# A fourth split block in the first pass, second degrees made at once, and convolution steps moved to later slots

## The chip, the cores and the metric

The kernel runs on one core of one Trainium2 chip. A time is the device time of one execution in microseconds (us); the time before is the median of three runs.

The core has five engines with a queue each: TensorE (PE; its weight loads are a row of their own, PEld), VectorE (DVE), ScalarE (ACT), GpSimd (POOL) and SyncE (SP, which issues most DMAs). They work side by side and meet at semaphores.

## The reference

A graph network of four layers with one adjacency matrix `adj` (4096 x 4096, fp32) and node features `x` (4096 x 128). In front of each layer stands `h = relu(layernorm(x))`, and each layer adds to `x`:

```
x += (adj^T @ h) / adj.sum(axis=0)                            # 0: message
A1 = adj + I;  d1 = (A1.sum(1) + 1e-8) ** -0.5
x += relu((d1 * A1 * d1^T) @ h @ W1)                          # 1: first convolution
d2 = where(A1.sum(1) > 0, A1.sum(1) ** -0.5, 0)
x += relu((d2 * A1 * d2^T) @ (h @ W2^T + b2))                 # 2: second convolution
u = h                                                         # 3: three rounds, only v of the last is added
repeat 3:  v = mlp_uv(adj @ u);  u = mlp_vu(adj @ v)
x += v
```

`mlp` is three layers of 128 x 128 with bias and leaky relu. Two sets of degrees are needed, `d1` by the first convolution from its start, `d2` only where the operand of the second convolution is made.

## The kernel before, in words

**Passes.** The matrix is read eight times: pass 0 for the message, then seven passes with the transposed matrix, two for the convolutions and five for the rounds. A pass has four superchunks `s` of 1024 columns, each with 32 pieces `k` of 128 rows (a piece is 128 x 1024 fp32, 512 KB). Pieces come through a ring of ten buffers; two pieces of each superchunk stay on the chip (`kept`).

**Passes 1 to 7.** ScalarE rounds a piece to `hi` (8 buffers, L419), DVE makes the rest `lo` (4 buffers, L671), and TensorE adds three products of 2 x 512 columns (L952, L955, L965): low operand by hi, high by hi, high by lo.

**Pass 0.** Here ScalarE makes `hi` and the row sums (L405). In the first superchunk all eight blocks of 128 columns are gathered: full fp32 matmuls with the piece as the stationary operand and `h0` (128 features and a column of ones) as the moving one (L921). In the other three superchunks the first `SPLIT` blocks are done by split products instead (L928, L930, L933), and the remaining blocks are gathered. For the split blocks DVE adds the piece to a running sum (L661) and makes `lo` (L664), both `SPLIT * 128` columns wide; behind the superchunk `sum_split` makes column sums with a column of ones (L976) and turns the blocks (L980), after ScalarE copied them (L427).

**Slots.** Each engine goes through the pieces in order; the steps of the superchunk before stand in slots, that is, behind the bulk work of piece k on that engine. A table says for each step the slot of the first and of the second half (`slots([(a, b, step), ...])`). So the step of slot 14 on ScalarE stands in its queue behind its own piece 14, wherever TensorE is. The tables have names: `message` and `message_end` (behind pass 0), `conv1`, `conv1_end`, `conv2`, `conv2_end`, and those of the rounds.

**A convolution's steps**, for each half of 512 nodes: ScalarE copies the accumulator (`copy_acc`), TensorE multiplies by the weight or turns (`weigh`, `turn`), ScalarE does relu and scaling (`relu_scaled`), DVE adds to `x` and takes statistics (`add_conv`, `stats_after`, `aggr_after`), GpSimd takes the inverse root (`inv_root`, L840), DVE makes the shift (`shift_after`, L758), ScalarE normalises (`norm_rows`, L443), TensorE turns the rows (`turn_norm`, L1001), ScalarE copies them (`copy_norm`), TensorE multiplies with the next weight (`second`: L1008 or L1015), and in `conv1` DVE adds a bias (`add_bias`) and ScalarE scales with `d2` (`scale_hw`), in `conv2` ScalarE stores (`store_next`). In the last superchunk of a pass `refilled_hi` and `refilled_lo` also make the next operand.

**Degrees.** In the last superchunk of pass 0 DVE makes both degrees for each group of 512 rows (`sum_degrees`, L710 to L714), GpSimd takes the root of both in one operation (`inv_root_degrees`, L861), ScalarE scales the next operand with the first (`weigh_rows`), DVE multiplies the second by a mask (`weigh_degrees`, L722).

**Identities.** In passes 1 and 2 GpSimd adds the identity to the pieces that hold the diagonal (`add_identity`, L882); ScalarE waits for that before it rounds such a piece. GpSimd's queue has first all roots of pass 0, the last one for the eighth group of degrees, and then for each superchunk the identities of its diagonal around the two `inv_root` of the superchunk before.

## Time and profile before

| | us |
|---|---|
| median of three runs (1581.98 to 1582.89) | 1582.75 |
| profiled execution | 1582.47 |
| its span | 1580.7 |
| TensorE busy | 1565.6 |
| VectorE busy | 1334.0 |
| ScalarE busy | 1267.2 |
| GpSimd busy | 124.9 |

The span is the time from the first to the last instruction; the profiled execution's own time is 1.8 us more. Busy times of the engines lie beside each other. A row of a timeline names start, duration, engine, line, operation and shapes, and in brackets how long the engine stood idle before it and what it waited for. The distance of two starts is the pace of an engine; durations of successive instructions can overlap. A busy TensorE may still pause between matmuls, as their ends are modelled.

### The profile page before, as it was taken

The page shows a single profiled execution, that of the slowest core. Times are in us where ns is not written, and L with a number is a line of the kernel's source. Part 1 is how long each engine was busy: PE and PEld are TensorE (multiplying, and loading weights), DVE is VectorE, ACT ScalarE, POOL GpSimd, SP SyncE. Part 2 cuts the span into 40 slices and gives each one's busy share as a digit, 9 for nine tenths or more (in the row PEclk, how much of TensorE's full clock was granted, in tenths as well). Part 3 has the DMA queues.
Part 4 walks back from the last instruction along what each step waited for, and adds up shares of the span by engine and source line. Part 5 has one row for each costly group of instructions (what it writes and reads, how often), then busy time and mean ns, then how long its engine had stood idle before and what let it go on. Part 6 is the DMA issues. An engine that isn't in the chain of part 4 may idle for free.

```text
span 1580.7 us, 22930 instructions
## 1 busy us (share of the span) xinstructions
PE 1565.6 (99%) x7991; PEld 1336.0 (85%) x7991; DVE 1334.0 (84%) x1701; ACT 1267.2 (80%) x1712; POOL 124.9 (8%) x121
## 2 busy tenths in 40 slices
PE   7999999999999999999999999999999999999998
PEld 7999997888888888888888888888888888888886
DVE  5477789898998999888988888888898888988886
ACT  7777788778888888878787778887787877887775
POOL 2200131220311211000000000000000000000000
PEclk9999999999999999999999999999999999999999
DMA  9999899999899999999999999999999999999994
GB/s 367 315 348 314 312 330 385 333 347 353 313 329 322 325 341 334 342 322 330 331 330 330 327 328 321 332 338 322 325 328 328 330 335 321 330 326 326 354 351 136
DMA packets 149589, 518.03 MB, mean 328 GB/s; under 512 B 16208, under 2 KB 24400, under 8 KB 149472
## 3 DMA queue, kind: packets, MB, share of 16 engines
q1 hardware_dynamic: 141072, 512.03, 91.5%
q10 hardware_dynamic: 7920, 3.93, 0.9%
q8 instruction: 63, 1.03, 0.3%
q0 software_dynamic: 480, 0.59, 0.1%
q14 instruction: 54, 0.44, 0.1%
HBM read 514.40 MB, written 2.10 MB: 327 GB/s over the span
## 4 chain that ended last, share of the span: by engine, by line
PE 93%; DVE 2%; ACT 2%; issue 2%; POOL 0%; DMA 0%; DVEq 0%; ACTq 0%; POOLq 0%
PE ps L965 24%; PE ps L952 24%; PE ps L955 24%; PE ps L921 11%; PE ps L1050 2%; DVE lo L671 1%; PE ps L1033 1%; PE ps L1032 1%; PE ps L1031 1%; PE ps L928 1%; PE ps L930 1%; PE ps L933 1%; ACT hi L419 1%; ACT rows L443 1%; PE ps L1015 0%
## 5 line engine op out<-in xcount | busy, mean ns | idle before, releaser
L671 DVE TENSOR_TENSOR lo<-ring,hi 128x1024 fp32r<-128x1024 f32 x840 | 1004.3, 1229 | 139.2 <-ACT hi L419 111.6
L419 ACT ACTIVATE hi<-ring 128x1024 fp32r<-128x1024 f32 x840 | 827.2, 1054 | 26.4 <-DVE xs L793 10.9
L952 PE MATMUL ps<-hi,h_lo 128*128 128x512 f32 x1792 | 560.0, 394 | 0.0
L965 PE MATMUL ps<-lo,h_hi 128*128 128x512 f32 x1792 | 553.5, 390 | 0.8 <-DVE lo L671 0.6
L955 PE MATMUL ps<-hi,h_hi 128*128 128x512 f32 x1792 | 552.5, 390 | 0.0
L965 PEld LDWEIGHTS ps<-lo,h_hi 128*128 128x128 f32 x1792 | 335.2, 188 | 74.1 <-DVE lo L671 4.5
L955 PEld LDWEIGHTS ps<-hi,h_hi 128*128 128x128 f32 x1792 | 336.4, 188 | 70.6
L952 PEld LDWEIGHTS ps<-hi,h_lo 128*128 128x128 f32 x1792 | 330.1, 188 | 63.4 <-issue 0.3
L921 PE MATMUL ps<-kept,ring 128*128 128x129 f32 x1472 | 182.0, 277 | 8.8 <-ACT kept L364 8.8
L510 ACT ACTIVATE rows<-ps,mb 128x512 f32<-128x512 f32 x120 | 82.6, 689 | 133.1 <-PE ps L965 76.0
L921 PEld LDWEIGHTS ps<-kept,ring 128*128 128x128 f32 x1472 | 179.5, 193 | 8.7 <-issue 8.7
L405 ACT ACTIVATE hi<-ring 128x1024 fp32r<-128x1024 f32 x128 | 134.3, 1050 | 33.0 <-DMA ring<-in_adj 31.1
L840 POOL TENSOR_TENSOR rstd<-var_eps,minus_half 128x4 f32<-128x4 f32 x32 | 52.5, 1642 | 397.9 <-DVE var_eps L592 397.9
L664 DVE TENSOR_TENSOR lo<-ring,hi 128x384 fp32r<-128x384 f32 x96 | 53.3, 555 | 34.3 <-PE ps L933 33.9
L671 DVE TENSOR_TENSOR lo<-kept,hi 128x1024 fp32r<-128x1024 f32 x56 | 68.9, 1231 | 9.4 <-ACT hi L419 7.2
L419 ACT ACTIVATE hi<-kept 128x1024 fp32r<-128x1024 f32 x56 | 58.9, 1052 | 0.0
L486 ACT ACTIVATE h_next<-ps 128x512 f32<-128x512 f32 x30 | 17.9, 598 | 45.4 <-PE ps L1050 34.5
L882 POOL TENSOR_TENSOR ring<-ring,ident 128x128 f32<-128x128 f32 x60 | 49.2, 839 | 61.3 <-DMA ring<-in_adj_t 61.1
L510 ACT ACTIVATE rows_hi<-ps,mb 128x512 fp32r<-128x512 f32 x76 | 52.2, 687 | 0.0
L785 DVE TENSOR_TENSOR rows_lo<-rows,rows_hi 128x512 fp32r<-128x512 f32 x76 | 51.9, 683 | 0.0
L928 PE MATMUL ps<-hi,h_lo 128*128 128x384 f32 x96 | 40.6, 423 | 0.0
L576 DVE BATCH_NORM_STATS2 stats<-xs 128x6 f32<-128x128 f32 x128 | 27.7, 277 | 10.5 <-DMA xs<-in_x 10.5
(101 smaller groups left out, 784.9 us busy)
## 6 DMA issues: line engine op xcount, KB each, us to landing
ring<-in_adj_t SPq DMA_DIRECT2D x840, 512.0 KB, 5.3
ring<-in_adj SPq DMA_DIRECT2D x128, 512.0 KB, 5.1
kept<-in_adj_t SPq DMA_DIRECT2D x8, 512.0 KB, 7.3
out<-xs ACTq DMA_DIRECT2D x8, 256.0 KB, 5.3
xs<-in_x ACTq DMA_DIRECT2D x7, 256.0 KB, 10.7
xs<-in_x SPq DMA_DIRECT2D x1, 256.0 KB, 3.4
mw<-in_L_gnn_uv_W POOLq DMA_DIRECT2D x3, 64.0 KB, 5.7
h_next<-in_L_gnn_vu_W POOLq DMA_DIRECT2D x2, 64.0 KB, 5.8
```

What stands on the lines that cost most here:

```text
L405: eng.activation(hi[:, k % HI, :], ring[:, n % RING, :], ACT.Copy, accum_out=row_part[:, k, s:s + 1]).then_inc(row_summed, 1)
L419: eng.activation(hi[:, k % HI, :], piece_source(k, s, G), ACT.Copy).then_inc(hi_ready, 1)
L510: op = eng.activation(to[:, h, :, :].rearrange("p q f -> p (q f)"), acc(s % 2, h) if i == 0 else tail(h), ACT.Prelu, bias=mb[:, b:b + 1], ...
L664: eng.tensor_tensor(lo[:, k % LO, 0:SPLIT_COLS], piece, hi[:, k % HI, 0:SPLIT_COLS].bitcast(F32), ALU.subtract).then_inc(sub_ready, 1)
L671: eng.tensor_tensor(lo[:, k % LO, :], piece_source(k, s, G), hi[:, k % HI, :].bitcast(F32), ALU.subtract).then_inc(lo_ready, 1)
L785: eng.tensor_tensor(rows_lo[:, :, :], rows[:, h, :, :], rows_hi[:, h, :, :].bitcast(F32), ALU.subtract)\
L840: eng.tensor_tensor(to, var_eps[:, h, :], minus_half[:, 0:TH], ALU.pow)\
L921: op = eng.matmul(nodes(s, j), ring[:, n % RING, j * P:(j + 1) * P], h0[:, k, :], start=first and (j % 2 == 0 or s > 0 and j == SPLIT), st ...
L928: eng.matmul(split_acc(s), b[:, k, :], hi[:, k % HI, 0:SPLIT_COLS], start=first, stop=False, skip_group_check=True)
L952: eng.matmul(acc(s % 2, h), b[:, k, :], hi[:, k % HI, h * BANK:(h + 1) * BANK], start=first, stop=False)
L955: eng.matmul(acc(s % 2, h), a[:, k, :], hi[:, k % HI, h * BANK:(h + 1) * BANK], start=False, stop=False)
L965: op = eng.matmul(acc(s % 2, h), a[:, k, :], lo[:, k % LO, h * BANK:(h + 1) * BANK], start=False, stop=last)
```

## The change

`SPLIT` becomes 4 (`TH`), so the split product covers one PSUM bank of 512 columns and four of the eight blocks are gathered; the accumulators are laid out anew. Of the degrees, only the first ones are made in the last superchunk of pass 0. The second ones are made for all rows at once: DVE in slot 22 of `message_end`, GpSimd's root behind the second `inv_root` of that stage, DVE's mask in slot 13 of the first `conv1` stage. GpSimd adds the first identities of pass 1 ahead of the last root of the first degrees, and in the third superchunk of a convolution pass its second `inv_root` stands behind five identities instead of eight. The steps of the convolutions from the shift on go to later slots.

```
-SPLIT = 3
+SPLIT = TH
...
-            at = s % 2 * 4 * BANK + (BANK if s > 0 and j == SPLIT else j * NODE)
+            at = s % 2 * 4 * BANK + j * NODE
...
             def conv(d_inv, *more):
-                return lambda G, s: slots([(3, 4, copy_acc), (6, 14, relu_scaled(d_inv)), (14, 22, norm_rows(True)),
-                                           (17, 25, copy_norm), *more], G, s)
+                return lambda G, s: slots([(3, 4, copy_acc), (6, 14, relu_scaled(d_inv)), (15, 23, norm_rows(True)),
+                                           (19, 27, copy_norm), *more], G, s)
...
-                return lambda G, s: slots([(3, 4, copy_acc), (6, 12, relu_scaled(d_inv)), (13, 18, norm_rows(True)),
-                                           (16, 21, copy_norm), *more], G, s)
+                return lambda G, s: slots([(3, 4, copy_acc), (6, 12, relu_scaled(d_inv)), (14, 19, norm_rows(True)),
+                                           (17, 22, copy_norm), *more], G, s)
...
-                "conv1": conv(d_inv1, (21, 30, scale_hw(False))),
+                "conv1": conv(d_inv1, (23, 30, scale_hw(False))),
-                "conv2": conv(d_inv2, (19, 28, store_next(hw_done, conv_turn, conv_next_ready, 1))),
-                "conv2_end": conv_end(d_inv2, (19, 25, tail_hi(hw_done, conv_turn))),
+                "conv2": conv(d_inv2, (21, 29, store_next(hw_done, conv_turn, conv_next_ready, 1))),
+                "conv2_end": conv_end(d_inv2, (20, 25, tail_hi(hw_done, conv_turn))),
...
-                eng.tensor_scalar(degree[:, part, 0], row_sum[:, part], 1.0, 1e-8, ALU.add, ALU.add)
-                eng.tensor_scalar(degree[:, part, 1], row_sum[:, part], 1.0, 1.2e-38, ALU.add, ALU.max)
-                eng.tensor_scalar(deg_pos[:, part], row_sum[:, part], 1.0, 0.0, ALU.add, ALU.is_gt)\
-                   .then_inc(deg_ready, 1)
+                eng.tensor_scalar(degree[:, part, 0], row_sum[:, part], 1.0, 1e-8, ALU.add, ALU.add).then_inc(deg_ready, 1)
+
+            def second_degrees():
+                eng.wait_ge(deg_summed, HALVES)
+                eng.tensor_scalar(degree[:, :, 1], row_sum[:, :], 1.0, 1.2e-38, ALU.add, ALU.max)
+                eng.tensor_scalar(deg_pos[:, :], row_sum[:, :], 1.0, 0.0, ALU.add, ALU.is_gt).then_inc(second_deg_ready, 1)
...
             def conv(*more):
                 return lambda G, s: slots([(7, 15, add_conv), (8, 16, stats_after), (9, 17, aggr_after),
-                                           (11, 19, shift_after), *more], G, s)
+                                           (12, 20, shift_after), *more], G, s)
...
-                    message((19, 25, end_lo))(G, s), {1: [lambda: weigh_degrees(HALVES - 1)]}),
-                "conv1": conv((19, 28, add_bias)), "conv1_end": conv_end((18, 23, add_bias), (21, 26, end_lo)),
+                    message((19, 25, end_lo))(G, s), {22: [second_degrees]}),
+                "conv1": lambda G, s: joined(conv((21, 28, add_bias))(G, s), {13: [weigh_degrees]} if s == 0 else {}),
+                "conv1_end": conv_end((19, 24, add_bias), (21, 27, end_lo)),
...
-                eng.tensor_tensor(deg_pow[:, part, :].rearrange("p t a -> p (t a)"),
-                                  degree[:, part, :].rearrange("p t a -> p (t a)"), minus_half[:, :], ALU.pow)\
+                eng.tensor_tensor(deg_pow[:, part, 0], degree[:, part, 0], minus_half[:, 0:TH], ALU.pow)\
                    .then_inc(deg_pow_ready, 1)
...
-            for j in range(4, HALVES):
+            for j in range(4, HALVES - 1):
                 inv_root_degrees(j)
...
-                    second = 0 if s == SC - 1 else len(diagonal(s))
+                    second = {2: TH + 1, SC - 1: 0}.get(s, len(diagonal(s)))
                     for k in diagonal(s)[:first]:
                         add_identity(p, k)
+                    if p == 1 and s == 0:
+                        inv_root_degrees(HALVES - 1)
                     inv_root(0, norm_turn(G), rstd[:, 0, :])
                     for k in diagonal(s)[first:second]:
                         add_identity(p, k)
                     inv_root(1, norm_turn(G), rstd[:, 1, :])
+                    if p == 1 and s == 0:
+                        inv_root_second_degrees()
...
             def conv(first, second):
-                return lambda G, s: slots([(2, 10, first), (13, 21, turn_norm), (17, 25, second)], G, s)
+                return lambda G, s: slots([(2, 10, first), (15, 23, turn_norm), (19, 27, second)], G, s)
 
             def conv_end(first, second):
-                return lambda G, s: slots([(2, 8, first), (13, 18, turn_norm), (16, 21, second)], G, s)
+                return lambda G, s: slots([(2, 8, first), (14, 19, turn_norm), (17, 22, second)], G, s)
```

## Rows read from the trace of the kernel before

**Rows 1.** Page, parts 1 (busy us, share, instructions) and 5 (busy, mean ns, idle).

```profile
PE 1565.6 (99%) x7991; PEld 1336.0 (85%) x7991; DVE 1334.0 (84%) x1701; ACT 1267.2 (80%) x1712; POOL 124.9 (8%) x121
...
L671 DVE TENSOR_TENSOR lo<-ring,hi 128x1024 fp32r<-128x1024 f32 x840 | 1004.3, 1229 | 139.2 <-ACT hi L419 111.6
```

**Rows 2.** Windows: PE, PEld, DVE, ACT, POOL busy (instructions), PEclk, DMA share, GB/s.

```profile
68.30:120.70 52.40, 52.40 (x418) 52.40 (x417) 36.42 (x95) 36.51 (x68) 2.58 (x2) 1.00 0.95 338
120.70:174.20 53.50, 53.50 (x428) 53.50 (x427) 37.72 (x97) 39.04 (x73) 2.56 (x2) 1.00 0.93 315
174.20:227.60 53.40, 53.40 (x426) 53.40 (x425) 42.95 (x137) 46.85 (x99) 19.56 (x16) 1.00 0.91 316
227.60:273.60 46.00, 45.89 (x203) 36.55 (x202) 44.13 (x69) 38.97 (x52) 5.91 (x4) 1.00 0.99 378
```

**Rows 3.** Timeline of PE, second split superchunk: start us, us, engine line operation.

```profile
124.02 1.28 PE L921 MATMUL ps<-kept,ring 128*128 128x129 f32 x10
...
125.49 0.33 PE L933 MATMUL ps<-lo,h_hi 128*128 128x384 f32 x1
125.66 0.72 PE L976 MATMUL ps<-ones,h_next 128*128 128x1 f32 x6
...
126.61 0.61 PE L921 MATMUL ps<-kept,ring 128*128 128x129 f32 x4
```

**Rows 4.** The chain that ended last, in order of time: start us, us, what.

```profile
124.18 1.12 PE ps L921 x10
```

**Rows 5.** Timeline of PE, a superchunk without a pause.

```profile
660.37 0.62 PE L952 MATMUL ps<-hi,h_lo 128*128 128x512 f32 x2
...
661.73 0.62 PE L952 MATMUL ps<-hi,h_lo 128*128 128x512 f32 x2
```

**Rows 6.** Timeline of DVE, third split superchunk and the stage behind it.

```profile
196.81 0.16 DVE L713 TENSOR_SCALAR degree<-row_sum 128x4 f32<-128x4 f32 x1
...
196.95 0.55 DVE L661 TENSOR_TENSOR cols<-cols,ring 128x384 f32<-128x384 f32 x1
...
198.68 0.67 DVE L606 TENSOR_TENSOR h_lo<-h_next,h_hi 128x512 fp32r<-128x512 f32 x1
199.27 0.55 DVE L661 TENSOR_TENSOR cols<-cols,ring 128x384 f32<-128x384 f32 x1
...
212.53 0.56 DVE L661 TENSOR_TENSOR cols<-cols,ring 128x384 f32<-128x384 f32 x1 [0.35 <-ACT hi L405]
...
213.57 0.56 DVE L661 TENSOR_TENSOR cols<-cols,ring 128x384 f32<-128x384 f32 x1
...
225.61 1.52 DVE L671 TENSOR_TENSOR lo<-ring,hi 128x1024 fp32r<-128x1024 f32 x1 [3.37 <-ACT hi L419]
```

**Rows 7.** Timelines of POOL and ACT between the passes.

```profile
222.32 1.64 POOL L861 TENSOR_TENSOR deg_pow<-degree,minus_half 128x8 f32<-128x8 f32 x1 [4.30 <-DVE deg_pos L714]
...
224.46 3.90 ACT L419 ACTIVATE hi<-ring 128x1024 fp32r<-128x1024 f32 x4 [3.89 <-issue]
...
275.45 5.94 POOL L882 TENSOR_TENSOR ring<-ring,ident 128x128 f32<-128x128 f32 x4 [20.11 <-DMA ring<-in_adj_t]
```

**Rows 8.** Line L1001: what PE waited for (us, times); PE's timeline there.

```profile
  ACT rows L443: 3.7, 8
...
294.02 0.61 PE L965 MATMUL ps<-lo,h_hi 128*128 128x512 f32 x2
294.93 0.66 PE L1001 MATMUL ps<-ident,rows 128*128 128x128 f32 x4 [0.29 <-ACT rows L443]
...
488.76 0.61 PE L965 MATMUL ps<-lo,h_hi 128*128 128x512 f32 x2
489.73 0.66 PE L1001 MATMUL ps<-ident,rows 128*128 128x128 f32 x4 [0.35 <-ACT rows L443]
```

**Rows 9.** Line L965: durations, first and last start, waits (us, times).

```profile
L965 PE MATMUL ps<-lo,h_hi x1792: 387/389/504, 228.5 to 1570.6; 128*128 128x512 f32 x200
...
  DVE lo L671: 5.1, 13
```

More of the change, by code:

```diff
@@ L191, in build @@
         deg_pow_ready = sem("deg_pow_ready")
+        second_deg_ready = sem("second_deg_ready")
+        second_deg_pow_ready = sem("second_deg_pow_ready")
         weighted = sem("weighted")
@@ L698, in add_message @@
                     xt = xs[:, bass.ds(t0 + q, 1), :].rearrange("p a f -> p (a f)")
-                    split = s > 0 and h == 0 and q < SPLIT
-                    at = block_sum(s, h, q)
+                    split = s > 0 and h == 0
                     op = eng.scalar_tensor_tensor(out=xt, in0=split_turned(s, q) if split else nodes(s, h * TH + q, 0, P),
-                                                  scalar=inv_deg[:, h, at:at + 1],
+                                                  scalar=inv_deg[:, h, q:q + 1],
                                                   in1=xt, op0=ALU.mult, op1=ALU.add)
@@ L711, in sum_degrees, with weigh_degrees @@
                 eng.wait_ge(deg_summed, j + 1)
-                eng.tensor_scalar(degree[:, part, 0], row_sum[:, part], 1.0, 1e-8, ALU.add, ALU.add)
-                eng.tensor_scalar(degree[:, part, 1], row_sum[:, part], 1.0, 1.2e-38, ALU.add, ALU.max)
-                eng.tensor_scalar(deg_pos[:, part], row_sum[:, part], 1.0, 0.0, ALU.add, ALU.is_gt)\
-                   .then_inc(deg_ready, 1)
-            def weigh_degrees(j):
-                part = slice(j * TH, (j + 1) * TH)
-                eng.wait_ge(deg_pow_ready, j + 1)
-                eng.wait_ge(deg_ready, j + 1)
-                eng.tensor_tensor(d_inv2[:, part], deg_pow[:, part, 1], deg_pos[:, part], ALU.mult)
-            def refilled_message(base):
-                steps = {}
-                for j in range(HALVES):
-                    steps[j * TH + 3] = [lambda j=j: sum_degrees(j)]
-                for j in range(HALVES - 1):
-                    steps[j * TH + 6] = [lambda j=j: weigh_degrees(j)]
-                return joined(steps, refilled_lo(base))
+                eng.tensor_scalar(degree[:, part, 0], row_sum[:, part], 1.0, 1e-8, ALU.add, ALU.add).then_inc(deg_ready, 1)
[3 more added lines that the diff above has]
+                eng.tensor_scalar(deg_pos[:, :], row_sum[:, :], 1.0, 0.0, ALU.add, ALU.is_gt).then_inc(second_deg_ready, 1)
+            def weigh_degrees():
+                eng.wait_ge(second_deg_pow_ready, 1)
+                eng.wait_ge(second_deg_ready, 1)
+                eng.tensor_tensor(d_inv2, deg_pow[:, :, 1], deg_pos[:, :], ALU.mult)
+            def refilled_message(base):
+                return joined({j * TH + 3: [lambda j=j: sum_degrees(j)] for j in range(HALVES)}, refilled_lo(base))
             def add_conv(h, G, s):
@@ L921, in gather @@
                         op = eng.matmul(nodes(s, j), ring[:, n % RING, j * P:(j + 1) * P], h0[:, k, :],
-                                        start=first and (j % 2 == 0 or s > 0 and j == SPLIT), stop=last,
+                                        start=first and j % 2 == 0, stop=last,
                                         skip_group_check=True)
```

18 lines of the change are left out of this document (10 added, 8 removed).

## The prediction

> **What bounds the kernel now.** I read the busy table first: TensorE is busy 99% of the span [rows 1], so every TensorE instruction saved is time saved, unless another engine then holds it up. The windows by stage come next [rows 2]: the three later superchunks of the first pass (one split by columns each) take 52.4, 53.5 and 53.4 us, TensorE without a pause and the granted clock at 1.00 (2.4 GHz), and VectorE (DVE) is busy 36.4, 37.7 and 43.0 us in them; in the first convolution superchunk DVE is at 44.1 of 46.0. So TensorE sets the pace, and DVE is the next in line, above all in the third split superchunk and just behind it. The timeline of TensorE then gives prices [rows 3 to 5], and the lines L1001 and L965 tell where TensorE waits in the convolution passes [rows 8, 9].
>
> The sum is made against the profiled execution, 1582.47 us (span 1580.7); the median of the runs is 1582.75, 0.28 above.
>
> **One more split block (the main term).** A piece of the first pass takes 1.64 us (124.02 to 125.66) [rows 3]. It holds five gathers, each two passes in the trace; ten passes take 1.12 us [rows 4], so a gather costs 0.224 us. The split product is three matmuls of 384 columns, 0.17 us from one start to the next (125.49 to 125.66) [rows 3]. At 512 columns a matmul of this type starts every 1.36/6 = 0.227 us [rows 5]. The change takes one gather away (-0.224) and widens three matmuls by about 0.053 each (+0.16): -0.064 us for a piece, 1.576 instead of 1.64, and over 96 pieces **-6.1 us**. Bounds: the widening, from two-decimal starts, is 0.05 to 0.057 each; a gather is at most (1.64 - 3 x 0.17)/5 = 0.226, and 0.208 if the change between the two kinds of matmul makes the three splits 0.6 together. That gives -0.048 to -0.071 a piece, -4.6 to -6.8.
>
> The sums behind each superchunk (sum_split) stand between 125.66 and 126.61: 0.95 us for three blocks [rows 3], 0.32 a block. Three times one block more: **+0.95** (0.7 to 1.3, as the first block may cost more than the others). ScalarE's copy of the split result is wider by a third; it runs three slots ahead of its reader and costs nothing.
>
> The loads must come faster: 524 kB in 1.576 us is 333 GB/s against 338, 315 and 316 now; the next stage moves 378 [rows 2], so I take no cost. Cover gone, the stages would keep their present length.
>
> **DVE in the third split superchunk.** Two DVE operations for a piece grow from 384 to 512 columns. At 384 a pair is repeated every 1.04 us (212.53 to 213.57), a 512-wide one lets the next start after 0.59 and lasts 0.67, a 384-wide one lasts 0.55 [rows 6]. So an operation grows by 0.07 to 0.13; I take 0.13 by the durations, a pair is 1.30. In the third window DVE's 42.95 us are 28 pairs (29.1), 2.0 of the next stage's first operations, and 11.9 of other steps. The change takes the second degrees out: 0.14 for each of eight sums (196.81 to 196.95) and seven short products, 1.6 together. After: 32 x 1.30 + 10.3 = 51.9 us of work against 53.4 - 2.0 + 0.3 = 51.7 us of TensorE. DVE is fully booked, and only its stock ahead of TensorE helps: four lo buffers, so about four periods less its own operation, 5.3 us. The steps crowd between pieces 9 and 25 (some 8.5 of the 10.3): 16 x 1.30 + 8.5 = 29.3 against 25.2, which takes 4.1 of the 4.7 us left at piece 9. It just holds. I put **+0.2** (0 to +2).
>
> The Trainium skill speaks against this: "VectorE: DVE Perf Modes", in its section on the TRN2 errata (SBUF-src ops pay a fixed extra latency per instruction), gives an fp32 tensor_tensor (N+151)/0.96 ns and says that the latency stands between instructions. By it a pair costs 1.38 us, the stock is 0.7 us short at piece 25, and the sum would be -7.15 instead of -7.65; the durations agree with the trace (0.55 at 384), but the starts here follow each other 0.52 apart.
>
> **Identities ahead of the last root.** Between the passes ScalarE idles 3.89 us (in front of 224.46) and DVE 3.37 (in front of 225.61): the first identities queue on GpSimd behind the last root of degrees, which waits for the last sum and ends at 223.96 [rows 6, 7]. Moved ahead, the adds need only their loads. Both idle times lie beside a busy TensorE; what they are worth is stock. DVE finishes its first operation of this stage at 227.1, TensorE takes it at 228.5 [rows 6, 9]: a stock of 1.4 us. The 3.4 us gained are spent by the 4 to 5 lost a stage earlier, so DVE enters with about 0.6 to 1.0, though without the 0.3 of GpSimd's disturbance (1.52 for an operation that takes 1.23 on the mean [rows 1, 6]) and without a late product. This stage's waits for lo, 1.2 us, stay nearly: **-0.3** (-1.2 to +1.5). The root moved behind eight adds is read by ScalarE at slot 23 of this stage, some 15 pieces after the last add. The second degrees (two DVE operations, some 0.2 us, one GpSimd root of four times the columns, 1.6 to 7 us) fall into GpSimd's idle 20 us before 275.45 [rows 7] and are read in the next superchunk; no DMA moves.
>
> **Norm turned later.** In front of the transposes of the normed rows (L1001) TensorE waits for ScalarE: 0.91 us from the last lo matmul at 294.02 instead of 0.46, 0.97 at 488.76 [rows 8]; two more (308, 356 us) come to 0.40 and 0.22. Excess 0.45 + 0.40 + 0.22 + 0.51, and 0.05 behind each in the second transpose: 1.8 us; the view's 3.7 is an upper end, as the weight loads' idle counts there too. The transposes now come two slots (2.7 us) later and the norm one slot (1.36) later, so one slot is gained, over twice the largest excess: **-1.8** (-1.8 to 0).
>
> **Waits for lo.** TensorE's other waits are for DVE (L965): 5.1 us as an upper end [rows 9]; read as gaps between starts they are 1.2 in the stage above, 1.1 at 398 to 421, 0.8 after 490. There ScalarE turned to the norm one slot before the next piece, and the bias, the shift and a refilled lo met in two slots. The bias goes to a slot of its own: **-1.0** of 1.9 (-1.9 to +1.9, the upper end if all double).
>
> **A new squeeze.** In the first convolution DVE's second bias now stands at slot 28, one behind TensorE's second weight at 27 (it was three). After slot 27 DVE does a bias (0.67, as wide as the row at 198.68) and a lo (1.23) in the 1.36 + 0.91 us before TensorE wants that lo: 0.37 spare, 0.1 beside GpSimd's adds (1.52). **+0.4** for three superchunks (0 to 1.5).
>
> **Sum**: -6.1 + 0.95 + 0.2 - 0.3 - 1.8 - 1.0 + 0.4 = -7.65: 1574.8 profiled, **1575.1** by the median.
>
> **Rivals.**
> *B, DVE becomes the bound at the pass's end.* With 512-wide operations at their full 0.68 and no overlap the pair is 1.36: the stock is 0.4 short (16 x 1.36 + 8.5 = 30.3, less 25.2 and 4.7), DVE enters the convolution with none, and the stage loses the 1.4 it had: +0.4 in place of 0.2, +1.4, the 0.3 not gained, and for steps that wait on each other 0.5 more: 1577.5. For it: 51.9 us of work in 51.7. Against: overlapping starts. The Trainium skill's rule on the errata, named above, would end here.
> *C, the waits change place.* The transposes come on time, and TensorE waits for lo instead, as DVE has 44.1 us of work in a stage of 46.0 [rows 2]: the last four terms fall to 0: 1577.8.
> *D, all waits go*: 1582.75 - 6.1 + 0.95 - 5.0 = 1572.6.
> *E, slower.* Beside GpSimd a DVE operation takes 1.52 instead of 1.23 [rows 1, 6]. If the wider operations went at 1.25 times 0.65 = 0.81 throughout the pass, DVE would set it: 192 x 0.81 + 20.3 of steps (10.3, and the 36.4 and 37.7 less 32 pairs, about 5 each) - 5 of stock = 170.8 against 159.3 now: 1582.75 + 11.5 - 2.4 = 1592. It decides from 0.75 us for an operation. Against: GpSimd is busy 2.6 us in two of the three stages [rows 2].
> *F, it doesn't do what it says.* If the loads hold the stages at their present length, only +0.95 and the later terms are left: 1581.
>
> **Numbers.** A (forecast, own range 1573.4 to 1577) 0.52, B 0.22, C 0.08, D 0.07, E 0.05, F 0.06. The range goes from 1571.9 to 1579.9, which takes in D, B and C with the dearer bounds of B's terms and leaves out E, F and the edges. About 0.2% (3.2 us) can be told from no change, so faster ends at 1579.6: A, nearly all of B, C and D, 0.87; same: F and the rest of B, 0.08; slower: E, 0.05.
>
> **What would show it.** The piece period in the split superchunks at 1.57 to 1.59 us (right), 1.64 (F), uneven with TensorE waiting for L664 (B, E). Pair starts on DVE 1.25 to 1.32 apart. ScalarE's idle in front of its first convolution piece below 1 us. No gap over 0.1 us in front of the transposes of normed rows. Waits for lo between 230 and 620 us at some 2 us in all; over 4 is C. A late lo at piece 29 of the first convolution would be the squeeze. The forecast is wrong where the first pass shortens by less than 4 us or where the stage behind it grows by more than 1.

## The result, and the profile after

The changed kernel takes **1576.3 us** (median of six runs, 1575.85 to 1576.8), against 1582.82 us (six runs, 1581.98 to 1583.15): 0.9961 of the time before, 95% interval 0.9952 to 0.9971. The profiled execution is 1576.24 us (span 1574.4), 6.23 less than the one before.

The page of the changed kernel, parts 1 and 5, for [rows 1]:

```profile
PE 1560.5 (99%) x7808; PEld 1319.2 (84%) x7808; DVE 1355.2 (86%) x1680; ACT 1267.6 (81%) x1712; POOL 143.6 (9%) x122
...
L669 DVE TENSOR_TENSOR lo<-ring,hi 128x1024 fp32r<-128x1024 f32 x840 | 1003.3, 1229 | 135.6 <-ACT hi L417 110.0
...
L662 DVE TENSOR_TENSOR lo<-ring,hi 128x512 fp32r<-128x512 f32 x96 | 66.7, 695 | 12.6 <-PE ps L937 12.5
```

TensorE is as full as before (99%) with 5.1 us less to do; DVE has 21 us more. The windows by stage say where, against [rows 2] (PE, PEld, DVE, ACT, POOL busy, PEclk, DMA share, GB/s):

```profile
68.05:118.80 50.75, 50.75 (x355) 46.66 (x354) 43.87 (x95) 37.24 (x70) 2.85 (x2) 1.00 0.97 346
118.80:170.90 52.10, 52.10 (x366) 47.97 (x365) 45.38 (x98) 38.87 (x73) 2.83 (x2) 1.00 0.94 324
170.90:223.00 52.10, 52.10 (x365) 47.93 (x365) 49.00 (x114) 47.73 (x99) 16.47 (x15) 1.00 0.94 324
223.00:269.10 46.10, 46.10 (x206) 36.94 (x205) 44.40 (x70) 38.66 (x51) 14.30 (x6) 1.00 0.99 380
```

From one first split product to the next, and from the last one to the first convolution matmul, the three split superchunks are 1.7, 1.4 and 1.2 us shorter, with DVE now at 44 to 49 us in each and a TensorE that never pauses; the first convolution superchunk is as long as it was. The loads ran at 324 to 346 GB/s without holding anything up, so rival F falls here.

From here on a *stage* is one of the first nine superchunks behind the first pass, and its length is the distance between the first matmuls of two of them. In the two profiles these lengths are (us):

| stage | 1 | 2 | 3 | 4 | 5 | 6 | 7 | 8 | 9 |
|---|---|---|---|---|---|---|---|---|---|
| before | 46.00 | 49.56 | 48.38 | 49.56 | 48.10 | 48.31 | 47.29 | 48.30 | 47.26 |
| after | 46.08 | 48.68 | 48.13 | 49.15 | 48.25 | 48.45 | 47.25 | 47.88 | 47.26 |

From the first to the last matmul of this account: the first split product starts at 68.97 us instead of 69.29 (0.22 of that is the gather saved in the first piece; the other 0.11 lies ahead of the changed parts, where executions differ by more than this); from there to the first convolution matmul 154.03 us instead of 158.33; from there to the last matmul 1347.57 instead of 1349.19. That is -0.33 - 4.29 - 1.62 = **-6.24 us**, and nothing behind stage 8 has moved.

**One piece.** TensorE's timeline in the second split superchunk, for [rows 3]:

```profile
121.32 0.48 PE L932 MATMUL ps<-hi,h_lo 128*128 128x512 f32 x1
...
122.09 1.05 PE L925 MATMUL ps<-kept,ring 128*128 128x129 f32 x8
122.90 0.47 PE L932 MATMUL ps<-hi,h_lo 128*128 128x512 f32 x1
...
123.67 0.95 PE L980 MATMUL ps<-ones,h_next 128*128 128x1 f32 x8
...
124.95 0.28 PE L925 MATMUL ps<-kept,ring 128*128 128x129 f32 x1
```

A piece takes 122.90 - 121.32 = 1.58 us (1.5867 over 27 pieces, 1.640 before). Read to the nanosecond, the distances behind L932, L934 and L937 are 315, 231 and 232 ns, and were 260, 176 and 173.5: the widening costs 169 ns. `sum_split` stands between 123.67 and 124.95, 1.28 us instead of 0.95.

**DVE in the third split superchunk**, its timeline, for [rows 6]:

```profile
212.24 0.69 DVE L662 TENSOR_TENSOR lo<-ring,hi 128x512 fp32r<-128x512 f32 x1
212.84 0.68 DVE L659 TENSOR_TENSOR cols<-cols,ring 128x512 f32<-128x512 f32 x1
213.44 0.69 DVE L662 TENSOR_TENSOR lo<-ring,hi 128x512 fp32r<-128x512 f32 x1
...
216.14 0.95 DVE L662 TENSOR_TENSOR lo<-ring,hi 128x512 fp32r<-128x512 f32 x1
217.01 0.94 DVE L659 TENSOR_TENSOR cols<-cols,ring 128x512 f32<-128x512 f32 x1
...
221.39 7.70 DVE L669 TENSOR_TENSOR lo<-ring,hi 128x1024 fp32r<-128x1024 f32 x6
```

A pair repeats every 1.20 us, or 1.74 where GpSimd's identities run beside it (216 to 219 us). I call *stock* the time from the end of DVE's product to the start of the matmul that takes it. It is never under 1.53 us in this superchunk (piece 25; 3.75 in the other two), and TensorE waits for DVE nowhere in the pass. The next stage's first product, started at 221.39, is ready 1.31 us before its matmul (223.93); before it was 1.42.

**ScalarE and GpSimd between the passes**, their timelines, for [rows 7]:

```profile
218.38 3.88 ACT L417 ACTIVATE hi<-ring 128x1024 fp32r<-128x1024 f32 x4
...
214.49 1.39 POOL L856 TENSOR_TENSOR deg_pow<-degree,minus_half 128x4 f32<-128x4 f32 x1 [4.77 <-DVE degree L709]
215.85 2.42 POOL L882 TENSOR_TENSOR ring<-ring,ident 128x128 f32<-128x128 f32 x3
...
255.36 6.34 POOL L862 TENSOR_TENSOR deg_pow<-degree,minus_half 128x32 f32<-128x32 f32 x1 [4.60 <-DVE deg_pos L715]
```

The identities start at 215.85, and ScalarE's first piece of the next pass has no idle time in front of it where there were 3.89 us. The root of the second degrees takes 6.34 us, with nothing behind it until 271.

**TensorE's waits**: the transposes (L1005, [rows 8]) and the low products (L969, [rows 9]), what PE waited for (us, times):

```profile
L1005 PE MATMUL ps<-ident,rows x64: 270/272/273, 293.1 to 636.7; 128*128 128x128 f32 x64
its engine sat idle before it (us, times) until:
who waited for it (us, times):
...
L969 PE MATMUL ps<-lo,h_hi x1792: 387/389/504, 223.9 to 1564.4; 128*128 128x512 f32 x200
...
  DVE lo L669: 4.0, 12
```

L1005 waits for nothing any more. The waits for lo, read as gaps between starts, are 0.87 us in stage 1, 0.16 in stage 2, 0.58 in stage 4, 0.07 in stage 5, 0.77 in stage 6 and 0.20 in stage 8: 2.65, against 3.10 (1.17, 0.09, 1.08, 0, 0.09, 0.67). So stage 6 has a wait that was not there, and two timelines there, of GpSimd and of ScalarE, show where it comes from:

```profile
465.19 8.78 POOL L882 TENSOR_TENSOR ring<-ring,ident 128x128 f32<-128x128 f32 x4 [26.24 <-DMA ring<-in_adj_t]
476.22 1.96 POOL L835 TENSOR_TENSOR rstd<-var_eps,minus_half 128x4 f32<-128x4 f32 x1 [2.26 <-DVE var_eps L590]
478.16 1.44 POOL L882 TENSOR_TENSOR ring<-ring,ident 128x128 f32<-128x128 f32 x3
...
478.79 2.96 ACT L417 ACTIVATE hi<-ring 128x1024 fp32r<-128x1024 f32 x3 [3.73 <-POOL ring L882]
```

The identities of the second half of this superchunk's diagonal stand in GpSimd's queue behind an inverse root that waits for DVE's variance until 476.22, and ScalarE stands 3.73 us for the first of them.

### The profile page after: what moved, and what is told of

Its sections match the earlier page's. It is cut to its first block, busy times and chain, and to the rows that moved or that the text cites. A ratio compares the mean times of both kernels' runs of the same rounds, so it can differ in the third digit from the quotient of the medians.

```text
span 1574.4 us, 22537 instructions
## 1 busy us (share of the span) xinstructions
PE 1560.5 (99%) x7808; PEld 1319.2 (84%) x7808; DVE 1355.2 (86%) x1680; ACT 1267.6 (81%) x1712; POOL 143.6 (9%) x122
## 4 chain that ended last, share of the span: by engine, by line
PE 97%; DVE 1%; ACT 1%; issue 0%; DMA 0%; POOL 0%; DVEq 0%; ACTq 0%; POOLq 0%
PE ps L969 25%; PE ps L956 25%; PE ps L959 25%; PE ps L925 9%; PE ps L1054 2%; PE ps L932 1%; PE ps L934 1%; PE ps L937 1%; PE ps L1037 1%; PE ps L1036 1%; PE ps L1035 1%; DVE lo L669 1%; PE ps L1012 0%; PE ps L1019 0%; PE ps L998 0%
## 5 line engine op out<-in xcount | busy, mean ns | idle before, releaser
L956 PE MATMUL ps<-hi,h_lo 128*128 128x512 f32 x1792 | 560.1, 394 | 0.0
L969 PE MATMUL ps<-lo,h_hi 128*128 128x512 f32 x1792 | 553.6, 390 | 0.3
L969 PEld LDWEIGHTS ps<-lo,h_hi 128*128 128x128 f32 x1792 | 335.2, 188 | 73.6 <-DVE lo L669 4.0
L925 PEld LDWEIGHTS ps<-kept,ring 128*128 128x128 f32 x1280 | 159.1, 193 | 17.2 <-issue 9.1
L925 PE MATMUL ps<-kept,ring 128*128 128x129 f32 x1280 | 160.1, 277 | 9.2 <-ACT kept L362 9.2
L662 DVE TENSOR_TENSOR lo<-ring,hi 128x512 fp32r<-128x512 f32 x96 | 66.7, 695 | 12.6 <-PE ps L937 12.5
L882 POOL TENSOR_TENSOR ring<-ring,ident 128x128 f32<-128x128 f32 x60 | 64.1, 1090 | 48.0 <-DMA ring<-in_adj_t 47.8
L932 PE MATMUL ps<-hi,h_lo 128*128 128x512 f32 x96 | 45.8, 477 | 0.0
L659 DVE TENSOR_TENSOR h_next<-h_next,ring 128x512 f32<-128x512 f32 x62 | 42.4, 684 | 1.8 <-ACT hi L403 1.7
```

The costliest lines, as they stand in the source:

```text
L662: eng.tensor_tensor(lo[:, k % LO, 0:SPLIT_COLS], piece, hi[:, k % HI, 0:SPLIT_COLS].bitcast(F32), ALU.subtract).then_inc(sub_ready, 1)
L882: eng.tensor_tensor(own, own, ident[:, :], ALU.add).then_inc(diag_added, 1)
L925: op = eng.matmul(nodes(s, j), ring[:, n % RING, j * P:(j + 1) * P], h0[:, k, :], start=first and j % 2 == 0, stop=last, skip_group_check= ...
L932: eng.matmul(split_acc(s), b[:, k, :], hi[:, k % HI, 0:SPLIT_COLS], start=first, stop=False, skip_group_check=True)
L956: eng.matmul(acc(s % 2, h), b[:, k, :], hi[:, k % HI, h * BANK:(h + 1) * BANK], start=first, stop=False)
L969: op = eng.matmul(acc(s % 2, h), a[:, k, :], lo[:, k % LO, h * BANK:(h + 1) * BANK], start=False, stop=last)
```

## The experiments

Two questions were open. Of the first pass, why 4.6 us came where 5.3 were put (6.1 less 0.6 for two sums and 0.2 for DVE); and what each of the small edits is worth, as the profile shows only their sum. The theory: the split product's width was priced too low, DVE has 1.5 us to spare in the third split superchunk, the early identities and the second degrees keep DVE's stock at the entry of stage 1, and the later slots remove the waits at the transposes. The rivals stand with each run.

The profiles differ by up to 1.8 us in when the first split product starts (68.5 to 70.3 us), also between kernels that are alike up to there, so beside the medians I use two stretches of the profiled execution: the *pass* (first split product to first convolution matmul) and the *rest* (from there to the last matmul).

| kernel | median us (runs) | ratio to before, 95% | pass | rest | stock at entry |
|---|---|---|---|---|---|
| before | 1582.82 (6) | | 158.33 | 1349.19 | 1.42 |
| changed | 1576.30 (6) | 0.9952 to 0.9971 | 154.03 | 1347.57 | 1.31 |
| only the fourth block | 1581.08 (10) | 0.9983 to 1.0002 | 155.21 | 1351.03 | 0.05 |
| all but the fourth block | 1580.18 (10) | 0.9976 to 0.9995 | 158.33 | 1346.86 | 4.32 |
| old slots | 1578.57 (10) | 0.9967 to 0.9985 | 154.05 | 1349.21 | 1.52 |
| last root first | 1578.03 (6) | 0.9960 to 0.9983 | 154.05 | 1349.28 | 0.06 |
| second degrees in the pass | 1578.05 (6) | 0.9958 to 0.9981 | 154.03 | 1348.18 | 0.64 |
| a fifth gather | 1597.09 (4) | 1.0076 to 1.0110 | 175.32 | 1347.34 | 4.84 |
| DVE + 64 columns | 1578.79 (10) | 0.9968 to 0.9987 | 155.49 | 1348.97 | 0.06 |
| DVE + 192 columns | 1584.23 (10) | 1.0003 to 1.0022 | 161.05 | 1348.07 | 0.06 |
| all identities ahead | 1575.03 (5) | 0.9943 to 0.9968 | 154.03 | 1346.55 | 1.32 |
| weight at slot 26 | 1575.64 (5) | 0.9945 to 0.9970 | 154.03 | 1346.88 | 1.56 |
| both of these | 1575.66 (5) | 0.9942 to 0.9969 | 154.03 | 1346.23 | 1.32 |

Each interval is against runs of the kernel before that were made together with the kernel of its line; the medians of those runs go from 1582.27 to 1582.82. So a difference of two medians of this table carries up to 0.55 us that is not the kernel's, and the stretches decide. Stage 1 varies too: in kernels that are alike up to its end it took 45.82 to 46.08 us.

**Only the fourth block** (the kernel before, with the split block and its accumulators alone):

```
-SPLIT = 3
+SPLIT = TH
```

> The kernel before with the fourth split block and nothing else: both degrees stay in the last superchunk of the first pass, the identities stay behind the last root, the convolution steps keep their old slots. My theory (the parts add, DVE's stock carries the wider split even with the second degrees): the first pass is 4.6 us shorter as in the changed kernel, the convolution passes keep their waits in front of the transposes (1.8 us), and the stage behind the pass waits 1 to 2 us more for lo, because DVE enters it late: 1579 us against 1582.8 before. Rival (DVE is the bound without the removal of the second degrees): TensorE waits for L664 in the third split superchunk for over 1 us, and the time is 1580.5 or more.

Measured 1581.08 us, which can't be told from no change. The piece period is the changed kernel's (1.586 to 1.587 us), and there is no wait for DVE in the pass: the stock never falls under 1.07 us. But DVE enters stage 1 with nothing. The timelines of PE and ACT between the passes:

```profile
222.94 0.40 PE L928 MATMUL ps<-lo,h_hi 128*128 128x512 f32 x1
224.36 0.71 PE L947 MATMUL ps<-hi,h_lo 128*128 128x512 f32 x2 [1.02 <-ACT hi L415]
...
225.87 0.72 PE L960 MATMUL ps<-lo,h_hi 128*128 128x512 f32 x2 [0.33 <-DVE lo L667]
...
223.16 3.90 ACT L415 ACTIVATE hi<-ring 128x1024 fp32r<-128x1024 f32 x4 [4.29 <-issue]
```

ScalarE's idle of 3.89 us before has become 4.29, and with the work of the pass 4.3 us shorter it is no longer covered: TensorE stands 1.02 us for ScalarE at the entry, 0.33 for DVE, and stage 1 grows to 47.99 us (46.08 in the changed kernel). The time of the rival came, not its mechanism, which was a wait inside the pass.

**All but the fourth block** (the changed kernel with the old split):

```
-SPLIT = TH
+SPLIT = 3
```

> The changed kernel with three split blocks again, all other parts kept. My theory (the parts add): the first pass is back at its old length, the later parts keep their 2.1 us: 1580.7 us. Rival (the parts help each other): DVE's stock is larger without the wide split, the waits for lo in the stage behind the pass (0.9 us in the changed kernel) go away too: 1579.8 us.

Measured 1580.18 us, between the two. The pass is that of before (158.33), the rest 2.33 us shorter: stage 1 is 45.34 us with 4.32 us of stock at its entry and still 0.49 of waits for lo, and the stages behind it are those of the changed kernel. So by the medians the small edits alone bring 2.6 us, the split block alone 1.7, and together they bring 6.5; by the stretches 2.3, 1.3 and 5.9. The parts don't add up: 2.1 to 2.3 us come only where both stand together.

**Old slots** (the changed kernel with every slot of the convolutions as before):

```
-            (15, 23, norm_rows(True)), (19, 27, copy_norm)
+            (14, 22, norm_rows(True)), (17, 25, copy_norm)
...
-            (15, 23, turn_norm), (19, 27, second)
+            (13, 21, turn_norm), (17, 25, second)
```

> The changed kernel with the convolution steps in the slots of the kernel before, the wide split, the identities and the degrees as in the changed kernel. My theory: the waits in front of the transposes of normed rows come back (1.8 us) and the waits for lo that came with the new slots (0.7 in the first conv2 stage, 0.4 in the last conv1 stage) go: 1577.3 us. Rival A (the slots are worth all of their 1.8): 1578.1. Rival B (the waits only change place): 1576.3, as the changed kernel.

The rest grows by 1.64 us (the profiled execution by 2.45, 0.78 of it a later start). What PE waited for at L1005 (us, times) is back:

```profile
  ACT rows L441: 4.2, 9
```

As gaps these waits are 0.98, 0.45 and 0.58 us in stages 2, 3 and 6 (0.96, 0.28, 0.57 before). The waits for lo in stages 4 and 8 are 1.08 and 0.58 again. But stage 6 has 0.09 of them and not 0.77: there the wait for lo has taken the place of the one at the transposes. In stages 2 to 9, which the slots reach, the kernel is 1.9 us longer (stage 1 was 0.26 shorter in this execution, which is its own variation). So the later slots are worth 1.9 us: 2.0 at the transposes and 0.9 at the low products of stages 4 and 8, less 0.7 in stage 6, 0.1 in stages 2 and 5 and 0.2 that I could not place. The time is nearer to rival A's than to the theory's, which had counted the waits that the new slots brought and not the old ones of stages 4 and 8 that come back. That the second inverse root stands behind five identities in the third superchunk was kept here and not tried by itself; its stages, 3 and 7, are 0.25 and 0.04 us shorter in the changed kernel than before, the 0.25 at the transposes.

**Last root first** (the last root of the first degrees ahead of the first identities again):

```
-            for j in range(4, HALVES - 1):
+            for j in range(4, HALVES):
...
-                    if p == 1 and s == 0:
-                        inv_root_degrees(HALVES - 1)
```

> The changed kernel with the last root of degrees ahead of the identities again. ScalarE then waits for the first identity at the pass's end: the first sum of the last group is made at 221.3 us, the root takes 1.4 to 2, the first add ends near 224.0, ScalarE's first piece near 225 instead of 219.4, DVE's first lo near 226.5, while TensorE wants it at 223.9. My theory: TensorE stands 2.5 to 3 us at the entry of the stage, part of which (0.9, the later waits for lo) is then saved: 1578.5 us. Rival (the stage makes it up as it did before, 1.2 us of waits in all): 1576.8.

The theory's size holds, but not the place of all the waits. The pass is unchanged; POOL and ACT between the passes:

```profile
220.07 1.01 POOL L856 TENSOR_TENSOR deg_pow<-degree,minus_half 128x4 f32<-128x4 f32 x1 [4.31 <-DVE degree L709]
221.05 6.33 POOL L882 TENSOR_TENSOR ring<-ring,ident 128x128 f32<-128x128 f32 x8
...
221.59 3.90 ACT L417 ACTIVATE hi<-ring 128x1024 fp32r<-128x1024 f32 x4 [3.24 <-issue]
```

ScalarE stands 3.24 us, the stock at the entry is 0.06 us, and stage 1 takes 47.78 us, with 2.4 us of waits; all other stages agree to 0.05. But at the entry TensorE stands only 0.6 us where 2.5 to 3 were put: ScalarE goes on at 221.59 and not at 225, and the other 1.8 us of waits come between 247 and 264 us, 0.4 of them for ScalarE's `hi`. One position in GpSimd's queue is worth 1.7 us.

**Second degrees in the pass** (both degrees with each sum, one root for both, the mask in the pass, as before; the last mask in slot 12 of the stage behind it, as the last root stays behind the identities):

```
-                eng.tensor_scalar(degree[:, part, 0], row_sum[:, part], 1.0, 1e-8, ALU.add, ALU.add).then_inc(deg_ready, 1)
+                eng.tensor_scalar(degree[:, part, 0], row_sum[:, part], 1.0, 1e-8, ALU.add, ALU.add)
+                eng.tensor_scalar(degree[:, part, 1], row_sum[:, part], 1.0, 1.2e-38, ALU.add, ALU.max)
+                eng.tensor_scalar(deg_pos[:, part], row_sum[:, part], 1.0, 0.0, ALU.add, ALU.is_gt).then_inc(deg_ready, 1)
```

> The changed kernel with both degrees made in the last superchunk of the first pass, as before (three DVE operations and one root of eight columns for a group, and the masks there). DVE gets back 1.6 us of work in that superchunk; the trace of the changed kernel shows a stock of 1.5 us ahead of TensorE at its lowest there, and 1.3 at the entry of the next stage. My theory: no wait in the pass, the entry stock falls to about 0, the next stage waits 0.5 to 1 us more for lo: 1577.0 us. Rival (ScalarE, not DVE, sets that stage, so the stock is not needed): 1576.3, as the changed kernel.

No wait comes into the pass (least stock 1.08 us instead of 1.53), but DVE enters stage 1 with 0.64 instead of 1.31, and the stage takes 46.53 us, 0.45 more; the rest is 0.61 longer. Of the profiled execution's 1.98 us more, 1.34 are a later start (70.30 us) and 0.61 this. The median lies 1.75 us above the changed kernel's (the six runs go from 1576.18 to 1578.30); what the stretches don't explain of it stays open. So the second degrees didn't decide the pass; what they cost is paid one stage later. With the 1.7 us of the root, these 0.6 are as much as the 2.3 us that the split block and the small edits bring only together.

**A fifth gather** (for each piece of the split superchunks one more gather, of the fourth block, into a bank whose content nothing reads; so the split product keeps its new width and the gathers their old count):

```
+                    if s > 0:
+                        eng.matmul(split_turned_wide(s), ring[:, n % RING, (SPLIT - 1) * P:SPLIT * P], h0[:, k, :],
+                                   start=first, stop=last, skip_group_check=True)
```

> The changed kernel with a fifth gather for each piece of the split superchunks, whose result nobody reads: 512-wide split products and five gathers. It measures the two terms of the main saving apart. The piece took 1.640 us before and 1.5865 in the changed kernel. If the gather is 0.224 as I put it, the piece is 1.81 us here, and the widening of three matmuls cost 0.170 instead of the 0.160 I put. Rival: the gather is worth only 0.214, the piece 1.80, and the widening was right at 0.160. TensorE alone sets the piece: about 96 x 0.224 = 21.5 us more, 1597.5 us (rival 1596.5).

TensorE's timeline in the second split superchunk:

```profile
136.74 0.47 PE L939 MATMUL ps<-hi,h_lo 128*128 128x512 f32 x1
...
137.52 0.38 PE L929 MATMUL ps<-kept,ring 128*128 128x129 f32 x2
137.74 1.06 PE L932 MATMUL ps<-kept,ring 128*128 128x129 f32 x8
138.55 0.48 PE L939 MATMUL ps<-hi,h_lo 128*128 128x512 f32 x1
```

The median lies between the two figures; the period decides. It is 1.8098 us over 27 pieces. Less the changed kernel's 1.5867 that is 0.223 for a gather, as the prediction had it; less the 1.640 of before it is 0.170 for the widening, which had been put at 0.160. The disputed 10 ns, 96 times, are 1.0 us.

**DVE with more to do** (the changed kernel with one more low product of 64 or 192 columns for each piece of the pass, into columns of `lo` that nothing reads):

```
+                    eng.tensor_tensor(lo[:, k % LO, SPLIT_COLS:SPLIT_COLS + 192], piece[:, 0:192],
+                                      hi[:, k % HI, 0:192].bitcast(F32), ALU.subtract)
```

> The changed kernel with one more DVE operation of 64 columns for each piece of the split superchunks (its result is not read), about 0.13 us a piece. It measures how far DVE is from being the bound. My theory: the lowest stock of 1.5 us in the third split superchunk is used up by piece 20, TensorE waits 0.5 to 1 us for L664 there and 1 us more in the next stage: 1578 us. Rival (DVE has room): within 0.3 us of the changed kernel, 1576.3 to 1576.6.

> The same with 192 columns, about 0.27 us a piece, so a DVE pair and its extra take 1.47 us against a piece of 1.587. My theory: the first two split superchunks still hold (47.0 and 5.5 us of DVE work against 51 to 52), the third lacks 3.3 us beyond the stock, the next stage 1.3: 1581 us. Rival 1 (DVE has room): 1576.6. Rival 2 (case E of the prediction, the bound is reached in all three): over 1584.

DVE's timeline with 192 columns, its window of the third split superchunk, and what L938 (the low product of the split) waited for:

```profile
204.83 0.69 DVE L659 TENSOR_TENSOR cols<-cols,ring 128x512 f32<-128x512 f32 x1
205.44 0.35 DVE L662 TENSOR_TENSOR lo<-ring,hi 128x192 fp32r<-128x192 f32 x1
205.71 0.68 DVE L663 TENSOR_TENSOR lo<-ring,hi 128x512 fp32r<-128x512 f32 x1
206.31 0.68 DVE L659 TENSOR_TENSOR cols<-cols,ring 128x512 f32<-128x512 f32 x1
...
172.30:230.50 58.20, 54.00 (x359) 46.12 (x358) 57.20 (x147) 47.36 (x99) 17.59 (x17) 1.00 0.88 296
...
  DVE lo L663: 13.1, 20
```

The extra operation costs 0.27 us a piece (205.44 to 205.71; 0.14 with 64 columns). With 64 the median is 2.5 us higher, a little over the theory's figure: the third split superchunk is 1.45 us longer, and the rest is 1.4 us longer as DVE enters stage 1 without stock. With 192 the median is 7.9 us higher: the pass is 7.0 us longer, nearly all of it in the third split superchunk, where DVE is busy 57.2 of 58.2 us (as gaps the waits are 6.9 us; the view's 13.1 counts the weight loads' idle too), while the first two keep their periods to 3 ns (1.5857 and 1.5897 us). So the theory had the place, and its size fell too small: the time is the one that rival 2 named (over 1584), without the bound in all three superchunks. Rival E, in which DVE sets the whole pass, is not near in the changed kernel: here DVE's pair of 1.20 us has grown by over a fifth before the second superchunk comes to the edge (a stock of 0.07 us at its piece 18, and 0.08 us more in all); in the first the stock stays at 0.66 or more.

**All identities ahead** (the second superchunk of a convolution pass, all of its identities ahead of GpSimd's first inverse root):

```
-                    first = {0: len(diagonal(s)), 1: TH}.get(s, 0)
+                    first = {0: len(diagonal(s)), 1: len(diagonal(s))}.get(s, 0)
```

> The changed kernel, with all eight identities of the second superchunk of a convolution pass ahead of GpSimd's first inverse root, instead of four. Theory: in the changed kernel ScalarE stands 3.7 us at 475 to 479 us, because the identity of piece 12 is queued behind the root of 476.22, which waits for VectorE's variance; that uses up VectorE's stock, and TensorE waits 0.77 us at pieces 17 and 18 of that superchunk (and 0.16 at the same place of the first convolution). If so, these two waits go, GpSimd is never ahead of ScalarE by less than the landing of a piece, and the time falls by 0.7 to 0.9 us, to 1575.5 (a size that only the stages show, as the whole is measured to about 1.5 us). Rival: the root, then behind eight adds, comes late to the norm, and TensorE waits at the transposes instead: the stage keeps its 48.45 us, and gaps of 0.3 us or more stand in front of L1005; 1576.3.

The theory holds in stage 6. Timelines of GpSimd and ScalarE at the place shown above:

```profile
465.67 11.02 POOL L882 TENSOR_TENSOR ring<-ring,ident 128x128 f32<-128x128 f32 x7 [26.33 <-DMA ring<-in_adj_t]
476.80 1.93 POOL L835 TENSOR_TENSOR rstd<-var_eps,minus_half 128x4 f32<-128x4 f32 x1
...
474.39 3.92 ACT L417 ACTIVATE hi<-ring 128x1024 fp32r<-128x1024 f32 x4 [0.27 <-POOL ring L882]
```

ScalarE goes on at 474.39 instead of standing until 478.79, the root is 0.6 us later and nobody waits for it, the waits for lo in stage 6 fall from 0.77 to 0.09 us and the stage from 48.45 to 47.71. The wait in stage 2 falls only from 0.16 to 0.09. The rest is 1.02 us shorter.

**Weight at slot 26** (`copy_norm` and the second weight of the second half one slot earlier):

```
-            (15, 23, turn_norm), (19, 27, second)
+            (15, 23, turn_norm), (19, 26, second)
```

> The changed kernel, with the copy of the normed columns and the second weight of the second half at slot 26 instead of 27 in the convolutions. Theory (the squeeze of the prediction): at 408.4 to 408.9 us VectorE waits 0.51 us for TensorE's second weight, one slot ahead of its bias, and has too little stock left for the refilled low operand and the kept piece; TensorE waits 0.46 us at piece 31. With a slot more between them VectorE does not stand before L735, that wait falls below 0.15, and the time by 0.4, to 1575.9. Rival: the late product is due to the refill and the kept piece alone (VectorE has 1.0 + 1.48 us for them against 1.36 a piece): the wait at piece 31 stays at 0.4 to 0.5; 1576.3.

DVE's timeline and TensorE's at the end of stage 4, first of the changed kernel:

```profile
408.92 0.69 DVE L735 TENSOR_TENSOR cols<-ps,bl 128x512 f32<-128x512 f32 x1 [0.51 <-PE ps L1012]
...
413.97 0.39 PE L965 MATMUL ps<-ident,h_hi 128*128 128x128 f32 x2
414.47 0.73 PE L969 MATMUL ps<-lo,h_hi 128*128 128x512 f32 x2
```

and then of the experiment:

```profile
408.81 0.68 DVE L735 TENSOR_TENSOR cols<-ps,bl 128x512 f32<-128x512 f32 x1
...
414.43 0.39 PE L965 MATMUL ps<-ident,h_hi 128*128 128x128 f32 x2
414.57 0.71 PE L969 MATMUL ps<-lo,h_hi 128*128 128x512 f32 x2
```

DVE no longer stands in front of the bias, the low product of piece 31 follows its neighbour after 0.14 us instead of 0.50, and stage 4 is 0.33 us shorter (48.82): the squeeze is shown, and the refill and the kept piece are not enough for it by themselves. GpSimd has a share in it: with all identities ahead DVE stands in front of the bias just as long (0.51 us), but the low operand of the kept piece takes 1.21 us instead of 1.48, as it begins ahead of the identity beside it, and the distance in front of piece 31's low product is 0.18 us, measured from the second of its two neighbours, instead of 0.39. With slot 26 that distance is 0.03 us. The rest is 0.69 us shorter, 0.25 of it in stage 1, which the edit doesn't reach.

**Both of these:**

> Both of these edits. Theory: the two waits are independent (different stages, different causes), so TensorE's waits for the low operand between 223 and 613 us fall from 2.64 us to 1.3 to 1.5, and the time to 1575.1. Rival: taking waits out of one stage brings the next one's steps forward into the same shortage of VectorE; the sum of waits stays above 2.2 and the time at 1576.

Stages 4 and 6 keep both gains (48.72 and 47.71 us), the waits for lo between 223 and 613 us are 1.64 us (1.3 to 1.5 were put, and over 2.2 by the rival), and the rest is 1.34 us shorter than the changed kernel's. By the stages this is the shortest kernel; by the medians the three of them (1575.03, 1575.64, 1575.66) can't be told apart from each other, and their intervals overlap with that of the changed kernel.

## Why the prediction was right, and where it was not

The forecast was case A, and its mechanism held in the main: 1575.1 us were predicted and 1576.3 measured, with the first pass 4.6 us shorter, nothing lost in stage 1 and the waits at the transposes gone. Against the sum of -7.65 the profile shows -6.24. By the steps:

- **One more split block, -6.1: mis-sized.** It brought 96 x (1.5867 - 1.640) = -5.1. The gather was right (0.224, measured 0.223); the term that failed is the widening, 0.160 us put and 0.170 measured. It had been read from starts with two decimals; its upper bound was 3 x 0.057 = 0.171, and that is what came. This 1.0 us is most of what the median is off (1.2).
- **sum_split, +0.95.** Measured 0.31 for each of three, +0.93, by the lengths of the superchunks (by the rows alone 0.33).
- **DVE in the third split superchunk, +0.2.** Measured 0. The working had two errors. The pair before was read as 1.04 us (212.53 to 213.57), where DVE follows ScalarE, whose timeline has a piece every 1.04 us there:

```profile
212.40 1.04 ACT L405 ACTIVATE hi<-ring 128x1024 fp32r<-128x1024 f32 x1
...
213.44 1.04 ACT L405 ACTIVATE hi<-ring 128x1024 fp32r<-128x1024 f32 x1
```

  Unhindered a pair is 0.94, as 192.19 to 193.13 of the same trace shows. The pair after is therefore 1.20, not 1.30. In the other direction, GpSimd's identities, moved forward into the pass, stretch DVE's operations to 0.95 us, which the working had only as a gain at the other end. The stock at piece 25 was put at 0.6 and is 1.53, and the loss was nothing. That the two errors partly cancelled is luck.
- **Identities, -0.3.** The waits for lo in stage 1 fell from 1.17 to 0.87 us, and DVE entered with 1.31 where 0.6 to 1.0 was put. The balance was right: the 3.4 us of DVE's idle time that were gained went into the shorter pass. The step's wording hid its weight, though: without the edit the same place costs 1.7 us (last root first), and moving the second degrees keeps another 0.45 to 0.6.
- **Norm turned later, -1.8.** The transposes' waits went from 1.8 us to none.
- **Waits for lo, -1.0 of 1.9: half of it failed.** Outside stage 1 they fell from 1.93 to 1.78 us, with the new squeeze in them. Stage 8 gained 0.5, and stage 4 1.0, of which the new squeeze below took 0.5. Stage 6 gave 0.7 back: with the wait at its transposes gone, TensorE reaches the shortage that the 3.73 us of ScalarE behind GpSimd's root leave. ScalarE stood there before too (4.36 us at 480; 4.37 with the old slots), and there TensorE waited 0.57 us at the transposes instead; the prediction had followed GpSimd's queue between the passes and not in this stage. It is a little of rival C, in one of its places.
- **A new squeeze, +0.4.** It came as 0.46 us, all of it in one stage (stage 4, piece 31, where the refill and a kept piece follow the bias) and not spread over three; that the total fits is partly luck.
- **Stages 1 to 9 together** came to -1.62 where the terms gave -2.4 (-0.3 - 1.8 - 1.0 + 0.4, and +0.31 for the sum_split that stands in stage 1). The waits listed explain -1.95 of it; the remaining 0.3 is in gaps of under 0.04 us that I did not resolve.

Rival B needed a pair of 1.36 to 1.38 us and lost its ground with the pair of 1.20. The Trainium skill's "VectorE: DVE Perf Modes", section on the TRN2 errata, has two figures for such an operation: (N+151)/0.96 ns, 0.69 us at 512 columns, which is what the trace shows as the duration (0.69), and a table row of 58 + N cycles, by an estimate 0.594 us at 512 columns, which is close to the distance of starts (0.60). The prediction had weighed the first as the pace; here the second is the pace.

Rival D was out of reach, as 2.65 us of waits stayed; E and F are refuted by the DVE experiments and by the period. One sum of rival E doesn't come out: 36.4 and 37.7 us less 32 pairs of 1.04 leave 3.1 and 4.4 us of steps, not about 5 each (6.3 and 7.6 with the pair of 0.94); that moves its 1592 by 3 or 4 us and decides nothing.

## What to carry to other kernels

When a stage is shortened, ask which idle times at its end were covered by its length: here the fourth split block alone brought 1.7 us and the small edits alone 2.6, but together 6.5, mostly because a 3.9 us idle time on ScalarE, harmless before, had to go with it. Price a change of a few per cent from the distance of starts over many repetitions, not from two rows with two decimals, and read an engine's pace only where no other engine sets it: DVE's pair of 1.04 us was ScalarE's pace. An instruction that waits in an in-order queue holds all that stands behind it: both the gain between the passes and the loss in stage 6 were one root on GpSimd ahead of identities that needed only their loads.

## What the hardware showed that I had not expected

- Matmuls of 512 columns in the split product let the next matmul start after 231 and 232 ns, those of a long run of the same kind after 227 ([rows 5]); the first one behind a gather lets the next start only after 315 ns, and a 384-wide one after 260. All at a granted clock of 1.00 (2.4 GHz).
- A DVE operation of 512 columns takes 0.95 us instead of 0.69 while GpSimd adds identities, and one of 1024 columns 1.48 instead of 1.23. With the last root first, where no identity runs in the pass, the operations at 216 to 219 us take 0.68. GpSimd's additions of 128 columns take 0.46 us where DVE is idle (between the passes of the kernel before) and up to 1.5 beside it. The Trainium skill's "SBUF — State Buffer", section "Who interferes with whom", lets a DVE instruction with two inputs in SBUF contend with a GpSimd one that reads SBUF, under an exclusive lock. The trace agrees in both directions. In the changed kernel all 26 low products of 1024 columns that took over 1.4 us began while an addition ran: that costs DVE 0.25 us. The 19 that began ahead of the addition beside them all kept their 1.2 us, and the addition had to wait: in 17 cases it ended 1.53 to 1.55 us after the start of the low product, in the other two, where DVE's low products followed each other without a pause, after 4.9 and 6.1 us.
- GpSimd's root takes 1.0 to 2.0 us for 128x4, 1.64 to 1.88 for 128x8 in the kernel before (up to 2.63 with the second degrees in the pass) and 6.34 for 128x32.
